# Value rows by way of DRAM in a fused cross-attention and mixture-of-experts kernel

## The chip, the core and the metric

The kernel runs on one core of one Trainium2 chip, as one program of five engines that work side by side: TensorE (PE, with its weight loads as PEld), VectorE (DVE), ScalarE (ACT), GpSimd (POOL) and SyncE (SP), which here only issues DMAs. The metric is the device time of one execution in microseconds (us). All data is float32.

## What is computed

```python
# x [64, 64, 256], ctx [64, 64, 128]; 16 heads of 16; the last 16 context rows are the "dca" rows
def attention(x, y, ...):
    kv_dca = (y[:, -16:] @ Wkv_dca + bkv_dca).reshape(b, 16, 2, H, HD)
    k_dca, v_dca = _ln(kv_dca[:, :, 0], ...), kv_dca[:, :, 1]
    q = _ln((x @ Wq + bq)...)                     # LayerNorm over each head
    k, v = _ln(y[:, :-16] @ Wk + bk ...), y[:, :-16] @ Wv + bv     # the 48 main rows
    return (_attn(q, k, v) + _attn(q, k_dca, v_dca)) @ Wo + bo     # two softmaxes, added
x = x + attention(_layernorm(x), ctx)
x = x + ffn(_layernorm(x))        # 16 experts of 128, top 2 of 4 groups of 4, relu squared,
                                  # plus a shared expert of 512
```

## The kernel before

The 64 batch entries are worked off in 16 groups of four. The two entries of a "pair" are told by b, the two pairs of a group by u. The attention stage runs from the start to 343 us, then come the shared expert, the routing and its scatter, the expert tiles, and the gathering of results. Every engine has its own instruction list, written out by hand: `step(i)` on each engine holds the work of several groups at different depths (on SP the loads of group i, the value placing of group i-3, the stores of group i-5), and semaphores tie the lists together. Each engine works strictly in its written order, and an SP that waits for a semaphore issues nothing that stands behind the wait.

The path of the value rows, by lines of the kernel before:

- Before the groups begin, the dca values of all 64 entries are computed into a staging tile, and `store_dca` (L486) stores them in 16 DMAs of 272 KB to `vd_dram`. The DRAM side of each is indexed [8, 16, 544] (8 blocks of pairs outermost, 16 rows, 2176 B each), the SBUF side has 128 partitions. POOL's first `add_bo` (L666) and the first placing wait for all of them.
- `project_v(g)` on PE (L1129) writes the main values of four entries into PSUM with 96 rows (48 rows of two pairs). `copy_v(g)` on ACT (L785, waits at L796) puts them into `v_pad`, which exists once. So `copy_v(g+1)` must wait until everything that reads `v_pad` for group g is done.
- `place_v(g)` on SP (L498, L500) then issues eight DMAs: four copy 48 rows of 4352 B from `v_pad` into `v_aug` (SBUF to SBUF), four fetch 16 rows of 4352 B from `vd_dram` into `v_aug`. `v_aug` has two buffers. All eight add to the semaphore `s_v`.
- `probs_v(g, u)` on PE (L1198) multiplies the softmax weights by `v_aug`.
- `project_k(g)` on PE (L1119) waits for `copy_v(g-1)`, since keys and values share a PSUM bank. Behind it on PE stand `scores(.., 1)` (L1162), `route` (L1244) and `transpose_xn2` (L1234); `copy_xn2T` on ACT (L785, `xn2T<-ps`) waits for the last of these, and SP's `store_xn2T` (L510) for `copy_xn2T`.

Other DMAs of a step on SP: `load_x` (L455, 256 KB) and `load_y` (L462, two of 48 KB), `store_xn2` (L505, 256 KB within SBUF), `store_xn2T` (L510, two of 128 KB to DRAM), and `zero_slots` (L517, two of 384 KB in each of 16 steps), which fills `slot_x`, the table that POOL scatters rows into after the attention stage. The order on SP within a step was: place_v(i-3), store_xn2(i-5), load_x(i), store_xn2T(i-5), load_y(i), zero_slots(i-3).

Of the kernel before, what the change touches and what calls it, by code (L numbers as in the profile page):

```python
# [91 lines left out]
def xattn_moe(nc, x, ctx, Wq, bq, Wk, bk, Wv, bv, Wkvd, bkvd, qn_w, qn_b, kn_w, kn_b, kd_w, kd_b, Wo, bo,  # L92
              router, e_bias, w_up, w_down, sh_up, sh_down, out):
    stack = ExitStack()
    with stack:
# [13 lines left out]
        vd_dram = [nc.dram_tensor(f"vd_dram{q}", [PAIRS * DCA, 2 * VROW], F32, kind="Internal").ap() for q in range(2)]  # L109
        vd_blocks = [v.rearrange("(u t k) n -> t u k n", u=8, k=DCA) for v in vd_dram]  # L110
# [55 lines left out]
        v_aug = sb("v_aug", [P, 2, 2, 2 * VROW])  # L166

        routing = v_aug[:, :, :, :].rearrange("p a u n -> p (a u n)")
# [57 lines left out]
        v_stage = [v_aug[:, :, :, :].rearrange("p a u n -> p (a u n)").rearrange("p (q n e) -> p q n e", q=2, n=DT),  # L226
# [85 lines left out]
        s_v = sem("v_rows_placed")  # L312
# [132 lines left out]
        def _(sp):  # L445
# [12 lines left out]
            def load_y(g):  # L458
                if g >= 1:
                    sp.wait_ge(s_yT_ps, g)  # L460
                for u in range(2):
                    sp.dma_start(y_in[u * SM:(u + 1) * SM, :, :],  # L462
                                 ctx[4 * g + 2 * u:4 * g + 2 * u + 2, 0:SM, :].rearrange("b k d -> k b d"))\
                        .then_inc(s_y_in, 16)
# [54 lines left out]

            def step(i):  # L520
                if active(i - 3):
                    place_v(i - 3)
                if active(i - 5):
                    store_xn2(i - 5)
                if active(i) and i >= 2:
                    load_x(i)
                if active(i - 5):
                    store_xn2T(i - 5)
                if active(i) and i >= 2:
                    load_y(i)  # L530
                if active(i - 3):
                    zero_slots(i - 3)
# [13 lines left out]
            sp.wait_ge(s_stT, 32 * 4)  # L546
# [4 lines left out]
            sp.wait_ge(s_stT, 32 * GROUPS)  # L551
# [64 lines left out]
        def _(pool):  # L616
# [126 lines left out]
            pool.wait_ge(s_zero, 32 * GROUPS)  # L743
# [39 lines left out]
        def _(act):  # L783
# [3 lines left out]
            def copy_yT(g):  # L787
# [3 lines left out]
                evac(yT[:, :, 0:MR], bank[0][:, 0:2 * MR].rearrange("p (b n) -> p b n", b=2)).then_inc(s_yT, 1)  # L791
# [51 lines left out]
            def main_blocks(g):  # L843
# [4 lines left out]
                src = bank[6][:, 0:SETS * MR].rearrange("p (s u k) -> p s u k", s=SETS, u=2)  # L848
                for j in range(4):
                    dst = k_bd[:, :, :, j, 0:SM].rearrange("p u s k -> p s u k")  # L850
# [22 lines left out]
            def copy_xn2T(g):  # L873
                act.wait_ge(s_x2T_ps, g + 1)
                if g >= 1:
                    act.wait_ge(s_stT, 32 * g)
# [119 lines left out]
            act.wait_ge(s_stT, 32 * GROUPS)  # L996
# [55 lines left out]
        def _(pe):  # L1052
# [60 lines left out]
            def project_k(g):  # L1113
# [4 lines left out]
                for b in range(2):  # L1118
                    last = pe.matmul(bank[5][0:MR, b * D:(b + 1) * D], yT[:, b, 0:MR], wkv_heads[:, 0, :, :],  # L1119
# [3 lines left out]
            def project_v(g):  # L1123
# [4 lines left out]
                for b in range(2):  # L1128
                    last = pe.matmul(bank[5][0:MR, b * D:(b + 1) * D], yT[:, b, 0:MR], wkv_heads[:, 1, :, :],  # L1129
# [22 lines left out]
            def scores(g, u):  # L1152
# [6 lines left out]
                for c in range(KC):  # L1159
                    for r in range(2):  # L1160
                        for b in range(2):
                            last = pe.matmul(score_ps[64 * b:64 * b + 64, r * 512 + c * CW:r * 512 + (c + 1) * CW],  # L1162
                                             qT[64 * r:64 * r + 64, u, c, 64 * b:64 * b + 64],
                                             k_bd[64 * r:64 * r + 64, u, 2 * b + c, :, :].rearrange("p j k -> p (j k)"),
# [21 lines left out]
            def probs_v(g, u):  # L1186

                if u == 0:
                    pe.wait_ge(s_v, 128 * g + 128)
# [650 lines left out]
```

## Time and profile before

| | us |
|---|---|
| three runs, median (lowest to highest) | 670.54 (668.41 to 676.25) |
| the profiled execution, its own time | 663.74 |
| its span, from the first to the last instruction | 662.0 |

The profile is of one execution on the one core. A row of the timeline gives start, duration, engine, line of the kernel, operation, output and inputs, count, and in brackets how long the engine had been idle ahead of it and who released it. SPq is SP's queue of DMA issues: its durations are those of issuing, not of moving the data. A row of the windows view gives the stretch, its length, then for each engine the busy time and count, the granted TensorE clock as a share of full speed (1.0 is 2.4 GHz), the mean busy share of the core's 16 DMA engines, and the GB/s that they moved.

### The profile page before, as it was taken

What the parts mean: (1) busy time and instruction counts of PE and PEld (TensorE: products, weight loads), DVE (VectorE), ACT (ScalarE), POOL (GpSimd) and SP (SyncE); (2) the same over time, 40 slices, a digit from 0 to 9 for tenths busy, and PEclk for the clock granted to TensorE, in tenths of its full rate; (3) what the DMA queues carried; (4) which work ended last, traced back from release to release, by engine and by line L of the source; (5) the groups of instructions that cost most, each with busy time, mean ns of one, the idle gap of its engine ahead of it and who ended that gap; (6) DMA issues with size and microseconds to landing.
All of it is one profiled execution on the core that took longest, in us unless ns stands there. A gap on an engine that the chain in (4) does not pass through costs nothing.

```text
span 662.0 us, 11768 instructions
## 1 busy us (share of the span) xinstructions
PE 518.5 (78%) x3871; PEld 406.8 (61%) x3872; DVE 350.8 (53%) x785; ACT 322.2 (49%) x614; POOL 263.0 (40%) x440
## 2 busy tenths in 40 slices
PE   1657898988979798888888991960399966799977
PEld 1335676766667676667764741850399955695746
DVE  4543777677647667777527780630144423482333
ACT  3416675666757576676725232030266632455140
POOL 2014554254244444444311277277200076504761
PEclk9978999899879899999878995986599997799989
DMA  6256655565545455655730663342367776757444
GB/s 159 62 202 189 173 151 138 154 170 170 156 123 138 134 159 159 159 163 149 202 121 32 205 239 129 134 167 103 129 202 249 232 232 188 207 188 237 153 117 129
DMA packets 81123, 107.62 MB, mean 163 GB/s; under 512 B 8098, under 2 KB 65204, under 8 KB 81076
## 3 DMA queue, kind: packets, MB, share of 16 engines
q1 hardware_dynamic: 70020, 84.07, 43.0%
q0 software_dynamic: 6144, 16.79, 7.8%
q10 hardware_dynamic: 4912, 6.16, 3.0%
q8 instruction: 27, 0.44, 0.3%
q14 instruction: 20, 0.16, 0.1%
HBM read 43.02 MB, written 46.40 MB: 135 GB/s over the span
## 4 chain that ended last, share of the span: by engine, by line
PE 36%; SPq 19%; DMA 11%; another core or an unknown queue 11%; issue 9%; ACT 7%; POOL 5%; ACTq 1%; DVE 1%; POOLq 0%; DVEq 0%
DMA v_aug<-vd_dram 7%; SPq L498 6%; PE ps L1396 5%; PE ps L1384 5%; PE ps L1308 4%; PE ps L1294 4%; SPq L500 4%; PE ps L1162 3%; SPq L486 3%; PE ps L1371 3%; PE ps L1244 2%; PE ps L1119 2%; SPq L517 2%; SPq L462 2%
## 5 line engine op out<-in xcount | busy, mean ns | idle before, releaser
L749 POOL DMA_INDIRECT slot_x<-XN,slot_i x64 | 62.8, 981 | 53.4 <-DVE slot_i L1693 34.5
L675 POOL TENSOR_TENSOR shift<-var,minus 128x2 f32<-128x2 f32 x20 | 3.9, 196 | 192.7 <-ACT root L819 192.7
L1371 PE MATMUL ps<-ident,XN 128*128 128x128 f32 x192 | 29.0, 298 | 42.6 <-ACT XN L785 38.2
L1308 PE MATMUL ps<-sd_sb,hid 128*128 128x256 f32 x256 | 59.4, 395 | 3.4 <-DVE res L1811 3.4
L1294 PE MATMUL ps<-xT_ch,su_sb 128*128 128x512 f32 x128 | 58.2, 611 | 1.5 <-ACT relu L989 1.3
L1308 PEld LDWEIGHTS ps<-sd_sb,hid 128*128 128x128 f32 x256 | 51.1, 200 | 12.8 <-issue 5.2
L1396 PE MATMUL ps<-down_sb,ea 128*128 x192 | 52.9, 426 | 6.9 <-issue 6.9
L1119 PE MATMUL ps<-wkv_sb,yT 128*96 128x256 f32 x64 | 20.3, 446 | 41.6 <-ACT v_pad L785 35.9
L1371 PEld LDWEIGHTS ps<-ident,XN 128*128 128x128 f32 x192 | 24.6, 154 | 46.0 <-issue 37.5
L1396 PEld LDWEIGHTS ps<-down_sb,ea 128*128 128x128 f32 x192 | 39.5, 216 | 13.3 <-issue 7.8
L989 ACT ACTIVATE relu<-ps 128x512 f32<-128x512 f32 x32 | 19.0, 595 | 58.5 <-PE ps L1294 43.2
L1384 PEld LDWEIGHTS ps<-XN,tile_w 128*128 128x128 f32 x384 | 46.2, 197 | 0.8
L1752 DVE COPY ey<-ps 128x512 f32<-128x512 f32 x48 | 30.9, 685 | 29.2 <-PE ps L1396 20.9
L1384 PE MATMUL ps<-XN,tile_w 128*128 128x128 f32 x384 | 46.1, 280 | 0.0
L1505 DVE TENSOR_REDUCE pmax<-ps 128x16 f32<-128x768 f32 x64 | 41.0, 681 | 7.3 <-PE ps L1162 7.2
L1294 PEld LDWEIGHTS ps<-xT_ch,su_sb 128*128 128x128 f32 x128 | 25.1, 198 | 31.4 <-issue 30.4
L785 ACT ACTIVATE tile_w<-up_sb 128x256 f32 x96 | 31.9, 411 | 19.7 <-issue 19.7
L785 ACT ACTIVATE probsT<-ps 128x1024 f32<-128x1024 f32 x32 | 32.4, 1020 | 18.3 <-PE ps L1182 17.8
L1512 DVE TENSOR_TENSOR probs<-ps,pmax 128x768 f32<-128x768 f32 x64 | 40.6, 674 | 0.0
L1162 PE MATMUL ps<-k_bd,qT 64*64 64x256 f32 x512 | 39.0, 424 | 1.1 <-ACT k_bd L851 1.0
L851 ACT ACTIVATE k_bd<-ps,k_b,k_w 128x384 f32<-128x384 f32 x64 | 37.8, 679 | 1.3 <-PE ps L1138 1.0
L1119 PEld LDWEIGHTS ps<-wkv_sb,yT 128*96 128x96 f32 x64 | 10.2, 181 | 45.6 <-issue 30.7
(205 smaller groups left out, 1148.4 us busy)
## 6 DMA issues: line engine op xcount, KB each, us to landing
v_aug<-v_pad SPq DMA_DIRECT2D x64, 204.0 KB, 3.9
slot_x<-zeros SPq DMA_DIRECT2D x32, 384.0 KB, 3.5
XN<-slot_x SPq DMA_DIRECT2D x24, 512.0 KB
slot_y<-ey SPq DMA_DIRECT2D x24, 512.0 KB
v_aug<-vd_dram SPq DMA_DIRECT2D x64, 68.0 KB, 3.8
x_in<-in_x SPq DMA_DIRECT2D x16, 256.0 KB, 2.9
XN<-xn SPq DMA_DIRECT2D x16, 256.0 KB, 2.4
xn2T_dram<-xn2T SPq DMA_DIRECT2D x32, 128.0 KB, 1.9
```

The source lines that it names most:

```text
L498: sp.dma_start(v_aug[64 * q:64 * q + SM, g % 2, u, :], v_pad_rows[u * SM:(u + 1) * SM, q, :])\
L749: pool.indirect_dma_start(slot_x[f][:, :], bass.IndirectOffsetOnAxis(ap=slot_i[:, k, t:t + 1], axis=0), XN2[:, t, :], None).then_inc(s_sca ...
L785: return act.activation(dst, src, ACT.Copy)
L1119: last = pe.matmul(bank[5][0:MR, b * D:(b + 1) * D], yT[:, b, 0:MR], wkv_heads[:, 0, :, :], start=True, stop=True)
L1162: last = pe.matmul(score_ps[64 * b:64 * b + 64, r * 512 + c * CW:r * 512 + (c + 1) * CW], qT[64 * r:64 * r + 64, u, c, 64 * b:64 * b + 64] ...
L1294: last = pe.matmul(ffn_bank[m], su_sb[:, k, m * P:(m + 1) * P], xT_ch[:, j, k, :], start=(k == 0), stop=(k == KC - 1))
L1308: last = pe.matmul(o, hid[:, j, m, t * P:(t + 1) * P], sd_sb[:, m, :], start=(m == 0), stop=(m == NM - 1))
L1371: last = pe.transpose(ffn_bank[2 + j // 2][:, ((j % 2) * KC + k) * P:((j % 2) * KC + k + 1) * P], xt[:, h, j, k * P:(k + 1) * P], ident[:, :])
L1384: last = pe.matmul(ffn_bank[h][:, j * P:(j + 1) * P], tile_w[:, h, j, k * MI:(k + 1) * MI], xtT[:, h, j, k, :], start=(k == 0), stop=(k == ...
L1396: last = pe.matmul(ffn_bank[4 + 2 * h + j // 2][:, (j % 2) * D:(j % 2 + 1) * D], ea[:, h, j * P:(j + 1) * P], down_w[:, bass.ds(offs[j], D ...
L1505: dve.tensor_reduce(pmax[:, u, c, :], score_cols[:, :, lo:hi], AX.X, ALU.max).then_inc(s_max, 1)
L1512: last = dve.tensor_tensor(probs[:, u, :, lo:hi], score_cols[:, :, lo:hi], pmax[:, u, c, :].unsqueeze(2).to_broadcast([P, H, hi - lo]), AL ...
```

## The change

- The dca values and the main values get one common table in DRAM, `v_dram`, indexed [group, q, row, b, u, 544]. A row is one partition of `v_aug`, with 48 main and 16 dca rows for each q.
- `store_dca` writes into that table. Its DRAM side is again [8, 16, 544].
- `store_v(g)` is new: two DMAs, one for each q, from `v_pad_rows[0:96, q, :]` (96 partitions of 4352 B) to `v_dram[g, q, 0:48]`, seen as "b k (u n)", that is [2, 48, 1088]. `copy_v(g+1)` now waits for them (semaphore `s_vst`).
- `place_v(g)` becomes one DMA of 128 partitions with 8704 B each, issued after `s_vst` has shown that the stores of the group landed.
- `load_y` becomes one DMA of 128 partitions (all 64 context rows), with b and u swapped in everything that follows from it: transposes, key blocks, slices of `v_aug`. `store_xn2T` becomes one DMA.
- `zero_slots` runs in the eight steps 8 to 15, with one DMA of 1536 KB in each.
- The order within a step on SP is now load_x(i), load_y(i), place_v(i-3), store_xn2(i-5), store_xn2T(i-5), store_v(i-2), zero_slots(i-8).

The core of the diff (hunks left out are the same swap of b and u, and semaphore counts that follow from the merging):

```diff
@@ -106,8 +106,8 @@
         pv_ps = [ps[:, 6:8, 0:4 * PVW], ps[:, 0:2, 0:4 * PVW]]
 
 
-        vd_dram = [nc.dram_tensor(f"vd_dram{q}", [PAIRS * DCA, 2 * VROW], F32, kind="Internal").ap() for q in range(2)]
-        vd_blocks = [v.rearrange("(u t k) n -> t u k n", u=8, k=DCA) for v in vd_dram]
+        v_dram = nc.dram_tensor("v_dram", [GROUPS, 2, SK, 2, 2, VROW], F32, kind="Internal").ap()
+        v_dca_rows = v_dram.rearrange("(v w) q r b u n -> w b u q v r n", w=2)
         xn2T_dram = nc.dram_tensor("xn2T_dram", [KC, P, NB * SQ], F32, kind="Internal").ap()
         slot_x = [nc.dram_tensor(f"slot_x{f}", [SLOTS, D], F32, kind="Internal").ap() for f in range(2)]
         slot_y = [nc.dram_tensor(f"slot_y{f}", [SLOTS, D], F32, kind="Internal").ap() for f in range(2)]
...
@@ -458,10 +459,8 @@
             def load_y(g):
                 if g >= 1:
                     sp.wait_ge(s_yT_ps, g)
-                for u in range(2):
-                    sp.dma_start(y_in[u * SM:(u + 1) * SM, :, :],
-                                 ctx[4 * g + 2 * u:4 * g + 2 * u + 2, 0:SM, :].rearrange("b k d -> k b d"))\
-                        .then_inc(s_y_in, 16)
+                sp.dma_start(y_in[:, :, :], ctx[4 * g:4 * g + 4, :, :].rearrange("(u b) k d -> (b k) u d", b=2))\
+                    .then_inc(s_y_in, 16)
 
             load_x(0)
             load_y(0)
...
@@ -481,24 +480,27 @@
             def store_dca():
 
                 for n in range(2 * DT):
+                    t, b = n // 2, n % 2
                     sp.wait_ge(d_v, n + 1)
                     for q in range(2):
-                        sp.dma_start(vd_blocks[q][n // 2, :, :, (n % 2) * VROW:(n % 2 + 1) * VROW],
-                                     v_stage[n // DT][:, q, n % DT, :]).then_inc(d_vst, 16)
+                        sp.dma_start(v_dca_rows[t // 2, b, t % 2, q, :, SM:SK, :], v_stage[n // DT][:, q, n % DT, :])\
+                            .then_inc(d_vst, 16)
+
+            def store_v(g):
+
+                sp.wait_ge(s_vp, g + 1)
+                for q in range(2):
+                    sp.dma_start(v_dram[g, q, 0:SM, :, :, :].rearrange("k b u n -> b k (u n)"), v_pad_rows[0:MR, q, :])\
+                        .then_inc(s_vst, 16)
 
             def place_v(g):
-
                 if g == 0:
                     sp.wait_ge(d_vst, 16 * 4 * DT)
-                sp.wait_ge(s_vp, g + 1)
+                sp.wait_ge(s_vst, 32 * (g + 1))
                 if g >= 2:
                     sp.wait_ge(s_pv_ps, 2 * g - 2)
-                for q in range(2):
-                    for u in range(2):
-                        sp.dma_start(v_aug[64 * q:64 * q + SM, g % 2, u, :], v_pad_rows[u * SM:(u + 1) * SM, q, :])\
-                            .then_inc(s_v, 16)
-                        sp.dma_start(v_aug[64 * q + SM:64 * q + SK, g % 2, u, :],
-                                     vd_dram[q][2 * DCA * g + DCA * u:2 * DCA * g + DCA * (u + 1), :]).then_inc(s_v, 16)
+                sp.dma_start(v_aug[:, g % 2, :, :, :], v_dram[g, :, :, :, :, :].rearrange("q r b u n -> (q r) b u n"))\
+                    .then_inc(s_v[g % 2], 16)
 
             def store_xn2(g):
                 sp.wait_ge(s_xn2, g + 1)
...
@@ -506,30 +508,28 @@
 
             def store_xn2T(g):
                 sp.wait_ge(s_x2T, g + 1)
-                for k in range(KC):
-                    sp.dma_start(xn2T_dram[k, :, 256 * g:256 * g + 256],
-                                 xn2T[:, k, :, :].rearrange("p u n -> p (u n)")).then_inc(s_stT, 16)
-
-            def zero_slots(g):
-
-                rows = SLOTS // GROUPS
-                for f in range(2):
-                    sp.dma_start(slot_x[f][rows * g:rows * g + rows, :].rearrange("(t p) d -> p t d", p=P),
-                                 zeros[:, :].unsqueeze(1).to_broadcast([P, rows // P, D])).then_inc(s_zero, 16)
+                sp.dma_start(xn2T_dram[:, :, 256 * g:256 * g + 256].rearrange("k p n -> p k n"),
+                             xn2T[:, :, :, :].rearrange("p k u n -> p k (u n)")).then_inc(s_stT, 16)
+
+            def zero_slots(n):
+
+                rows = SLOTS // 4
+                sp.dma_start(slot_x[n // 4][rows * (n % 4):rows * (n % 4 + 1), :].rearrange("(t p) d -> p t d", p=P),
+                             zeros[:, :].unsqueeze(1).to_broadcast([P, rows // P, D])).then_inc(s_zero, 16)
 
             def step(i):
+                if active(i):
+                    load_x(i)
+                    load_y(i)
                 if active(i - 3):
                     place_v(i - 3)
                 if active(i - 5):
                     store_xn2(i - 5)
-                if active(i) and i >= 2:
-                    load_x(i)
-                if active(i - 5):
                     store_xn2T(i - 5)
-                if active(i) and i >= 2:
-                    load_y(i)
-                if active(i - 3):
-                    zero_slots(i - 3)
+                if active(i - 2):
+                    store_v(i - 2)
+                if 8 <= i < 16:
+                    zero_slots(i - 8)
 
             def load_chunks(i):
                 for j in range(2):
...
@@ -740,7 +740,7 @@
                 step(i)
 
 
-            pool.wait_ge(s_zero, 32 * GROUPS)
+            pool.wait_ge(s_zero, 16 * 8)
             pool.wait_ge(s_stx, 16 * GROUPS)
             for f in range(2):
                 pool.wait_ge(s_slot, f + 1)
...
@@ -799,7 +800,7 @@
             def copy_v(g):
                 act.wait_ge(s_v_ps, g + 1)
                 if g >= 1:
-                    act.wait_ge(s_v, 128 * g)
+                    act.wait_ge(s_vst, 32 * g)
                 else:
                     act.wait_ge(s_v1, 5)
                 evac(v_pad_heads[0:MR, :, :, 0:HD], bank[5][0:MR, :].rearrange("p (h q d) -> p q h d", q=2, d=HD))\
...
@@ -1083,11 +1084,11 @@
             last.then_inc(s_prep_ps, 1)
 
             def transpose_y(g):
-                pe.wait_ge(s_y_in, 32 * g + 32)
+                pe.wait_ge(s_y_in, 16 * g + 16)
                 if g >= 3:
                     pe.wait_ge(s_pT, 2 * g - 4)
-                for b in range(2):
-                    last = pe.transpose(bank[0][:, b * MR:(b + 1) * MR], y_in[0:MR, b, :], ident[0:MR, 0:MR])
+                for u in range(2):
+                    last = pe.transpose(bank[0][:, u * P:(u + 1) * P], y_in[:, u, :], ident[:, :])
                 last.then_inc(s_yT_ps, 1)
 
             def transpose_x(g):
...
@@ -1186,7 +1187,7 @@
             def probs_v(g, u):
 
                 if u == 0:
-                    pe.wait_ge(s_v, 128 * g + 128)
+                    pe.wait_ge(s_v[g % 2], 16 * (g // 2 + 1))
                 elif active(g + 3):
                     pe.wait_ge(s_yT, g + 4)
                 pe.wait_ge(s_pT, 2 * g + (u + 1))
...
@@ -1197,8 +1198,7 @@
                             for b in range(2):
                                 last = pe.matmul(pv_ps[u][64 * b:64 * b + 64, c, hp * PVW:(hp + 1) * PVW],
                                                  probsT[:, u, r, n * P + 64 * b:n * P + 64 * b + 64],
-                                                 v_aug[:, g % 2, u, b * VROW + (4 * c + hp) * PVW:
-                                                       b * VROW + (4 * c + hp + 1) * PVW],
+                                                 v_aug[:, g % 2, b, u, (4 * c + hp) * PVW:(4 * c + hp + 1) * PVW],
                                                  start=True, stop=True)
                 last.then_inc(s_pv_ps, 1)
 
```

## Rows read from the trace of the kernel before

**Rows 1.** The page: busy us, share of the span and instructions of each engine
```profile
PE 518.5 (78%) x3871; PEld 406.8 (61%) x3872; DVE 350.8 (53%) x785; ACT 322.2 (49%) x614; POOL 263.0 (40%) x440
```

**Rows 2.** Waits of the whole span: engine, line, releaser, us in total, times, longest
```profile
ACT v_pad L785 <- DMA v_aug<-vd_dram: 42.2, 15, 4.8
...
PE ps L1119 <- ACT v_pad L785: 35.9, 13, 6.6
...
DVE bn L1444 <- DMA x_in<-in_x: 24.7, 12, 3.8
```

**Rows 3.** Timeline of SP's queue, one group in the middle
```profile
120.83 0.69 SPq L498 DMA_DIRECT2D v_aug<-v_pad  x1
...
126.38 0.58 SPq L500 DMA_DIRECT2D v_aug<-vd_dram  x1
...
134.95 0.82 SPq L510 DMA_DIRECT2D xn2T_dram<-xn2T  x2
135.82 1.04 SPq L462 DMA_DIRECT2D y_in<-in_ctx  x2
136.90 0.96 SPq L517 DMA_DIRECT2D slot_x<-zeros  x2
```

**Rows 4.** Timeline of ACT: value copies and the xn2T copies behind them
```profile
110.88 0.60 ACT L785 ACTIVATE v_pad<-ps 96x512 f32<-96x512 f32 x1 [4.19 <-DMA v_aug<-vd_dram]
117.30 0.60 ACT L785 ACTIVATE xn2T<-ps 128x512 f32<-128x512 f32 x1 [0.74 <-PE ps L1234]
129.97 0.60 ACT L785 ACTIVATE v_pad<-ps 96x512 f32<-96x512 f32 x1 [1.96 <-DMA v_aug<-vd_dram]
134.33 0.60 ACT L785 ACTIVATE xn2T<-ps 128x512 f32<-128x512 f32 x1 [0.28 <-PE ps L1234]
...
223.41 0.60 ACT L785 ACTIVATE v_pad<-ps 96x512 f32<-96x512 f32 x1 [4.52 <-DMA v_aug<-vd_dram]
229.73 0.60 ACT L785 ACTIVATE xn2T<-ps 128x512 f32<-128x512 f32 x1 [0.73 <-PE ps L1234]
...
311.13 0.60 ACT L785 ACTIVATE v_pad<-ps 96x512 f32<-96x512 f32 x1 [2.89 <-DMA v_aug<-vd_dram]
314.46 0.60 ACT L785 ACTIVATE xn2T<-ps 128x512 f32<-128x512 f32 x1 [0.73 <-PE ps L1234]
```

**Rows 5.** Timeline of PE: one group, and the last probs_v
```profile
130.72 1.07 PE L1119 MATMUL ps<-wkv_sb,yT 128*96 128x256 f32 x4 [1.03 <-ACT v_pad L785]
...
143.40 2.12 PE L1198 MATMUL ps<-v_aug,probsT 128*64 128x68 f32 x64
...
336.35 2.12 PE L1198 MATMUL ps<-v_aug,probsT 128*64 128x68 f32 x64 [0.33 <-ACT probsT L785]
```

**Rows 6.** The chain of waits while the dca values are stored
```profile
28.58 0.59 SPq L486
...
45.22 1.26 SPq L486
...
46.52 8.94 DMA vd_dram<-X
```

**Rows 7.** Windows: dca stores alone, with loads beside them, placings, the clock after a wait
```profile
43.00:47.00 4.00, 0.81 (x5) 0.45 (x3) 2.61 (x8) 0.77 (x2) 1.34 (x5) 0.69 0.53 200
50.00:55.00 5.00, 4.58 (x19) 3.99 (x20) 0.69 (x1) 2.34 (x5) 1.91 (x2) 0.52 0.90 311
121.00:127.00 6.00, 6.00 (x51) 4.91 (x50) 4.45 (x11) 4.31 (x6) 0.00 (x0) 1.00 0.96 260
...
486.00:500.00 14.00, 14.00 (x106) 13.36 (x106) 6.26 (x10) 8.57 (x22) 0.00 (x0) 1.00 0.81 254
...
224.00:229.00 5.00, 4.84 (x30) 3.42 (x31) 1.98 (x3) 3.13 (x7) 2.67 (x6) 0.64 0.25 79
```

**Rows 8.** The page's DMA issues: count, KB each, median us from issue to landing
```profile
XN<-xn SPq DMA_DIRECT2D x16, 256.0 KB, 2.4
```

**Rows 9.** Timeline of DVE: the statistics of x in the same group
```profile
136.42 0.75 DVE L1444 BATCH_NORM_STATS2 bn<-x_in 128x6 f32<-128x256 f32 x2 [2.25 <-DMA x_in<-in_x]
```

More of the change, by code:

```diff
@@ L164, in xattn_moe @@
         desc = sb("desc", [P, 1, E])
-        v_aug = sb("v_aug", [P, 2, 2, 2 * VROW])
-        routing = v_aug[:, :, :, :].rearrange("p a u n -> p (a u n)")
+        v_aug = sb("v_aug", [P, 2, 2, 2, VROW])
+        routing = v_aug[:, :, :, :, :].rearrange("p a b u n -> p (a b u n)")
         def routing_part(first, n):
@@ L225, in xattn_moe @@
         kn_d = XN2[:, 4 * DT:6 * DT, :].rearrange("p (t b) d -> p t b d", b=2)
-        v_stage = [v_aug[:, :, :, :].rearrange("p a u n -> p (a u n)").rearrange("p (q n e) -> p q n e", q=2, n=DT),
+        v_stage = [routing.rearrange("p (q n e) -> p q n e", q=2, n=DT),
                    X2[:, 2 * DT:2 * DT + 4 * VROW // 128, :].rearrange("p n d -> p (n d)")[:, 0:2 * DT * VROW]
@@ L311, in xattn_moe @@
         s_v1 = sem("v_padding_ready")
-        s_v = sem("v_rows_placed")
+        s_vst = sem("v_rows_stored")
+        s_v = [sem(f"v_rows_placed{n}") for n in range(2)]
         s_s_ps = sem("scores_in_psum")
@@ L545, in _ @@
                 step(i)
-            sp.wait_ge(s_stT, 32 * 4)
+            sp.wait_ge(s_stT, 16 * 4)
             load_chunks(0)
             step(GROUPS + 4)
-            sp.wait_ge(s_stT, 32 * GROUPS)
+            sp.wait_ge(s_stT, 16 * GROUPS)
             sp.wait_ge(s_stx, 16 * GROUPS)
@@ L790, in copy_yT @@
                     act.wait_ge(s_v_ps, g)
-                evac(yT[:, :, 0:MR], bank[0][:, 0:2 * MR].rearrange("p (b n) -> p b n", b=2)).then_inc(s_yT, 1)
+                evac(yT[:, :, 0:MR].rearrange("p u (b k) -> p u b k", b=2),
+                     bank[0][:, 0:2 * P].rearrange("p (u b k) -> p u b k", u=2, b=2)[:, :, :, 0:SM]).then_inc(s_yT, 1)
             def copy_xT(g):
@@ L847, in main_blocks @@
                     act.wait_ge(s_s_ps, 2 * g)
-                src = bank[6][:, 0:SETS * MR].rearrange("p (s u k) -> p s u k", s=SETS, u=2)
+                src = bank[6][:, 0:SETS * MR].rearrange("p (s k) -> p s k", k=SM)
                 for j in range(4):
-                    dst = k_bd[:, :, :, j, 0:SM].rearrange("p u s k -> p s u k")
+                    dst = k_bd[:, :, :, j, 0:SM].rearrange("p u s k -> p (u s) k")
                     last = act.activation(dst, src, ACT.Identity, bias=k_b4[:, j:j + 1], scale=k_w4[:, j:j + 1])
@@ L875, in copy_xn2T @@
                 if g >= 1:
-                    act.wait_ge(s_stT, 32 * g)
+                    act.wait_ge(s_stT, 16 * g)
                 evac(xn2T[:, :, :, :].rearrange("p k u n -> p u k n"),
@@ L995, in _ @@
             shared_step(0)
-            act.wait_ge(s_stT, 32 * GROUPS)
+            act.wait_ge(s_stT, 16 * GROUPS)
             act.wait_ge(s_stx, 16 * GROUPS)
@@ L1117, in project_k @@
                     pe.wait_ge(s_vp, g)
-                for b in range(2):
-                    last = pe.matmul(bank[5][0:MR, b * D:(b + 1) * D], yT[:, b, 0:MR], wkv_heads[:, 0, :, :],
+                for u in range(2):
+                    last = pe.matmul(bank[5][0:MR, u * D:(u + 1) * D], yT[:, u, 0:MR], wkv_heads[:, 0, :, :],
                                      start=True, stop=True)
@@ L1127, in project_v @@
                     pe.wait_ge(s_pT, 2 * g - 3)
-                for b in range(2):
-                    last = pe.matmul(bank[5][0:MR, b * D:(b + 1) * D], yT[:, b, 0:MR], wkv_heads[:, 1, :, :],
+                for u in range(2):
+                    last = pe.matmul(bank[5][0:MR, u * D:(u + 1) * D], yT[:, u, 0:MR], wkv_heads[:, 1, :, :],
                                      start=True, stop=True)
@@ L1163, in scores @@
                                              qT[64 * r:64 * r + 64, u, c, 64 * b:64 * b + 64],
-                                             k_bd[64 * r:64 * r + 64, u, 2 * b + c, :, :].rearrange("p j k -> p (j k)"),
+                                             k_bd[64 * r:64 * r + 64, u, 2 * c + b, :, :].rearrange("p j k -> p (j k)"),
                                              start=True, stop=True)
@@ L1329, in _ @@
                     for c in range(KC):
-                        last = pe.transpose(dca_bank[t][:, (b * KC + c) * P:(b * KC + c + 1) * P],
+                        last = pe.transpose(dca_bank[t][:, (2 * c + b) * P:(2 * c + b + 1) * P],
                                             kn_d[:, t, b, c * P:(c + 1) * P], ident[:, :])
```

## The prediction

> **What bounds the kernel now.** I read the page first [rows 1]: no engine is full over the span of 662.0 us, PE is busiest with 78%. Then the waits, since the attention stage is a ring of short instructions on five engines: ACT waits 42.2 us in 15 places for the last placing of values, PE waits 35.9 us at L1119 for ACT's copy of the values, and DVE 24.7 us for x [rows 2]. So the placing is on the path. Its cycle is seen in the timelines. ACT copies the values of a group at 129.97 and ends the xn2T copy 4.96 us later, at 134.93 [rows 4]. SP was waiting for exactly that and issues xn2T at 134.95, then y, the zeros, and the eight placings [rows 3]; those eight take from 120.83 to 126.96, 6.1 us of issuing, and land some 3 us later, when ACT copies the next group. From 110.88 to 311.13 there are 11 such rounds [rows 4]: 18.2 us each. PE needs less: from its first instruction behind the wait (130.72) to the end of probs_v (143.40 + 2.12 = 145.52) it runs without a gap for 14.8 us [rows 5].
>
> **The change, part by part.**
>
> *Eight placings leave the ring.* `copy_v(g+1)` waits no more for them but for the two stores. By itself this gives back ACT's 42.2 us, of which PE sees 35.9 [rows 2].
>
> *Two stores come in, and they are the heart of the case.* The question is how many of the 16 DMA engines they use. The nearest DMAs are the dca stores, 272 KB each, whose DRAM side has 8 as outermost dimension and whose SBUF side has 128 partitions. In a stretch in which nothing but their queue runs (43 to 47 us) the busy share is 0.53 at 200 GB/s [rows 7]: half of the engines, 8 of 16, at 200/8 = 25 GB/s each. It wasn't the issuing that held them back: the last one had been issued by 46.5 and landed 8.94 us later [rows 6], so some 7 us of work were still queued when the issuing ended. Nor was it the memory: as soon as other loads run beside them, the share is 0.90 and the rate 311 GB/s [rows 7]. And consecutive ones used the same 8 engines, or with several queued the share would have gone up. Placings, with 48 or 16 rows outermost, reach a share of 0.96 [rows 7]. I read this as: a DMA uses as many engines as its outermost dimensions on both sides can be dealt out to. The new stores have 2 ("b") outermost in DRAM and 96 partitions in SBUF. That makes two engines, and the same two for both stores and every group.
> The Trainium skill says the same more sharply ("DMA: Bandwidth & Descriptors", section "Why a DMA increments its semaphore by 16 and not by 1"): the engine count is the largest number up to 16 that divides both outermost sizes, and it is the lowest-numbered engines that are taken; by it 8 and 128 give 8, which the trace bears out, and 2 and 96 give 2.
> Price: both stores of a group move 2 x 96 x 4352 B = 836 KB. On two engines at 25 GB/s each that is 16.6 us; on eight, at 200 GB/s, 4.2 us. Around the data comes a fixed part: the 256 KB store of xn lands after 2.4 us [rows 8], of which at 16 x 25 GB/s 0.65 us are data, so 1.75 us. Stores landed: 18.35 us after the issue.
>
> *The new ring.* T is the issue of the stores of a group. Landed and ACT's next copy: T + 18.35. From there to the end of the xn2T copy: 4.96 us at full clock; where ACT had waited over 4 us, it was 117.90 - 110.88 = 7.0 and 230.33 - 223.41 = 6.9 us [rows 4], with a granted clock of 0.64 in the latter [rows 7], near the lower of the two levels (1.2 and 2.4 GHz) for much of it: PE had been idle ahead of it. The wait will now be longer every time, so I take 6.9. Then the one xn2T DMA, 0.4 to 0.5 us of issuing (0.82 for two, [rows 3]), and the next stores: 18.35 + 6.9 + 0.5 = 25.75 us per round against 18.2. Bounds: 23.8 at full clock; and if the two engines ran only at the 21 to 17 GB/s that all 16 show when every one is busy with mixed traffic (311/14.4 and 260/15.4, [rows 7]), the data would take 19.3 to 24.6 us and the round 28.5 to 33.8.
>
> *Other traffic on the two engines.* Each also carries a sixteenth of everything else in a round: x 262 KB, y 131, the new load 1114, xn 262, xn2T 262, in all 2031 KB. At 313 GB/s for all 16 (254/0.81, [rows 7]) that is 6.5 us, in all 23.1 us, just under 25.75: hidden. In the eight steps with zeros 1573 KB come on top, 5.0 us: 16.6 + 6.5 + 5.0 = 28.1 us, over 25.75, so there the two engines themselves set the round. Bounds for this: 25.75 (if the rest went at 402 GB/s) and 16.6 + 3605/260 = 30.5.
>
> *The one load per group.* 1114 KB, 3.6 us of data and 1.75 around it. It is issued as soon as the stores landed, together with ACT's copy; PE needs it some 13 us later at probs_v (143.40 against 130.72, [rows 5]). Hidden, except for the last group. If the stores were quick it would be hidden as well.
>
> *Waits on SP.* Behind `place_v`'s new wait for the stores stand the xn and xn2T stores and the next `store_v`; all three need ACT's copy chain, which waits for the same stores. x and y are now ahead of the placing, but on the two engines behind the stores: they land within about 1 us of ACT's copy, and DVE asks for x some 4 us after that copy (136.42 less 2.25 of idle time, against 129.97, [rows 4, 9]). So DVE's 24.7 us go, at no gain here. The second store may take SP long to issue (the dca stores went from 0.59 to 1.26 us each, [rows 6]); bounds 0.6 and 8.3 us, but whatever stands behind it waits for the same two engines: 0.
>
> *Merged DMAs.* y, xn2T and zeros save about 0.5 + 0.4 + 0.9 us ([rows 3], halves of the pairs and all of the zeros outside their eight steps) of SP's issuing per group; the SP is not the limit then, 0 (up to 1.8 a round if it were). The y transposes have 128 in place of 96 rows, two instructions per group, and key blocks are reordered without a change in count: 0, at most 0.2 us a round either way. The dca stores stay as they are. After the attention stage nothing changes; POOL's wait for the zeros lies far behind step 15.
>
> **The sum.** The dca stores end at 55.5 [rows 6]. They use the same first engines, so the stores of group 0 land 16.6 us and a little later, near 73, and ACT copies group 1. Groups 2 and 3 have no xn2T chain yet: 19.2 us each, 111.4. Group 4 adds the first chain: 25.75, 137.1. Groups 5 to 7: 3 x 25.75, to 214.4. Groups 8 to 15: 8 x 28.1 = 224.8, to 439.2. It was 311.13 [rows 4]: 128.1 us later. Tail: before, the last probs_v started 25.2 us after the last copy (336.35, [rows 5]). Now 3.9 us (311.13 to 315.06, [rows 4]) and 0.5 to the stores, up to 1 more at the low clock, 18.35 to land, 5.4 for the load: 28.9, so 3.7 us more. In all +131.8. 663.74 + 131.8 = 795.5 us for an execution like the profiled one. The three runs lay 4.7 to 12.5 us above that execution, their median 6.8; since another profiled or timed execution may fall on either side, I add half of that: 799.
>
> **The rivals.**
> *The stores spread over 8 to 16 engines.* For it: the change makes fewer and larger DMAs, and the SP's issue pace of the dca stores (272 KB in about 1.3 us, 209 GB/s) happens to match their 200 GB/s, so one could hold the pace, not the engines, responsible. Against it: the 7 us of queue at the end and the immediate rise to 0.90. Then 836 KB take 2.1 to 4.2 us, landed after 3.9 to 6 us, while ACT has 13 us between its xn2T copy and the next value copy (18.2 less 4.96). The placing's wait goes and PE's own 14.8 us, with some low clock 15.3, set the round: 12 rounds (the 11 and the one ahead of them) x 2.9 = 35 us less, 629 us profiled, 634 as a median. This is the faster side; it decides from 4 engines on (836/100 = 8.4 us, a round of 15.6 to 17.5).
> The Trainium skill's rule for large transfers (same page, "Measured": batch DMAs to at least 1 MiB) speaks for this rival; the row with the 272 KB stores at half the engines speaks against size being all that counts.
> *The two stores on two different pairs of engines.* They would run side by side: 8.3 + 0.6 + 1.75 + 4.96 + 0.5 = 16.1 us a round, 2.1 less than now: 640 to 650. Against it: the share of 0.53 with many stores queued.
> *The two engines are slower than one alone*, at 21 GB/s and worse: 15 rounds x 2.7 us or more on top, 840 and up. For it: the mixed traffic shows such rates; against it: in the dca stretch 25 GB/s held, and the 14 other engines will be mostly idle.
>
> **How the numbers follow.** Two engines at about the rate taken: 0.77. Two engines, much slower (above 850): 0.06. Spread: 0.11. Two pairs: 0.04. No change to speak of, by gains and losses that cancel: 0.02. So slower 0.83, same 0.02 (within 1%, about what a measurement can tell from no change), faster 0.15. The likeliest case alone reaches from 770 to 850: rounds at the lower bounds take 4 x 1.95 + 8 x 2.35 = 27 us off, data at 21 GB/s puts 15 x 2.7 = 40 on, and a slower rest in the steps with zeros 8 x 2.4 = 19, of which I take half. The range has to leave out at most 2 in 10: 745 to 855.
>
> **What would show it.** Right: ACT waits some 9 us, 15 times, at its value copy, now for the stores of `v_pad`; the store's time to landing is 18 us and more; the DMA share in the attention slices drops to 2 to 4 tenths; the first load of `xT_ch` starts near 475 instead of 343 us; rounds are longer in the steps with zeros. Wrong: stores that land within 6 us, a full PE in the attention stage, and rounds of 15 us.

## The result, and the profile after

The changed kernel takes 799.7 us as a median of 10 runs (794.7 to 803.6), against 669.5 for the kernel before in the same runs: a ratio of 1.2005, 95% interval 1.1946 to 1.2063. The profiled execution took 794.3 us with a span of 792.6.

The page of the kernel after, its first part, answers to [rows 1]. PE runs the same number of matmuls, is busy 24.9 us longer with them, since many ran at a lower clock (below), and fills a smaller share of a longer span:

```profile
PE 543.4 (69%) x3871; PEld 418.5 (53%) x3872; DVE 351.3 (44%) x785; ACT 323.9 (41%) x614; POOL 263.8 (33%) x440
```

The waits of its whole span (engine, line, releaser, us in total, times, longest) answer to [rows 2]:

```profile
ACT v_pad L785 <- DMA v_dram<-v_pad: 150.1, 15, 11.8
DVE k_sb L1494 <- PE ps L1120: 145.9, 15, 13.1
PE ps L1120 <- ACT v_pad L785: 134.8, 15, 12.0
```

ACT's wait at its value copy went from 42.2 to 150.1 us, again 15 times, and has a new releaser: the stores. DVE and PE hand the same wait on. DVE's waits for x fell from 24.7 to 4.0 us.

How many engines carry the stores is read from a window in which nothing else moves (152 to 160 us of the kernel after; the last two columns are DMA share and GB/s), as in [rows 7]:

```profile
152.00:160.00 8.00, 7.14 (x109) 5.64 (x107) 7.11 (x16) 4.24 (x7) 2.46 (x7) 1.00 0.13 52
```

0.13 is two engines of 16 (0.125), and 52 GB/s is 26 for each. The stores of both q are on their way in this window; on two different pairs of engines the share would have been 0.25. The page's DMA issues (count, KB each, median us to landing) show what other transfers took:

```profile
v_aug<-v_dram SPq DMA_DIRECT2D x16, 1088.0 KB, 6.9
...
slot_x<-zeros SPq DMA_DIRECT2D x8, 1536.0 KB, 22.3
...
x_in<-in_x SPq DMA_DIRECT2D x16, 256.0 KB, 9.4
XN<-xn SPq DMA_DIRECT2D x16, 256.0 KB, 5.4
```

The x load of the kernel before, in its page:

```profile
x_in<-in_x SPq DMA_DIRECT2D x16, 256.0 KB, 2.9
```

The load of 1088 KB, issued after the stores have landed, takes 6.9 us. The x load of a quarter of that size takes 9.4, where it took 2.9, since it is issued while the stores are still moving (at 160.42, with the stores landing at 167.84) and a share of it has to go through their two engines. The 5.4 us of xn (2.4 before [rows 8]) are not such a case: xn is issued behind the load of 1088 KB, after the stores have landed. The one of 170.95, in a group without zeros, landed after 2.6 us, and with quick stores (the first experiment below) the median is 7.5.

One round of the ring, from the chain of the kernel after (start, us, what):

```profile
149.64 18.20 DMA v_dram<-v_pad
...
167.92 0.61 ACT v_pad L785
168.53 0.14 issue
168.66 1.99 PE ps L1120 x4
170.66 1.92 PE ps L1163 x16
172.57 1.30 PE ps L1244 x8
173.87 0.50 PE ps L1234 x4
...
174.39 0.61 ACT xn2T L785
...
175.01 0.37 SPq L511
...
175.43 0.62 SPq L493
176.05 0.04 issue
176.09 18.62 DMA v_dram<-v_pad
```

From copy to copy (167.92 to 194.79) 26.9 us pass, and 18.6 of them are the stores. L1120 takes 1.99 us here and 1.07 before [rows 5]: PE had been idle, and its granted clock is 0.50 over these 1.99 us (168.66 to 170.65), the lower of the two levels.

ACT's value copies show the rounds of different depth:

```profile
73.25 0.60 ACT L785 ACTIVATE v_pad<-ps 96x512 f32<-96x512 f32 x1 [10.87 <-DMA v_dram<-v_pad]
94.91 0.60 ACT L785 ACTIVATE v_pad<-ps 96x512 f32<-96x512 f32 x1 [8.87 <-DMA v_dram<-v_pad]
...
142.12 0.60 ACT L785 ACTIVATE v_pad<-ps 96x512 f32<-96x512 f32 x1 [10.43 <-DMA v_dram<-v_pad]
...
222.64 0.60 ACT L785 ACTIVATE v_pad<-ps 96x512 f32<-96x512 f32 x1 [8.28 <-DMA v_dram<-v_pad]
...
440.75 0.60 ACT L785 ACTIVATE v_pad<-ps 96x512 f32<-96x512 f32 x1 [10.78 <-DMA v_dram<-v_pad]
```

These are groups 1, 2, 4, 7 and 15. The last stands at 440.75 and stood at 311.13 [rows 4]. The first xT_ch load, which ends the attention stage, was issued at 476.65 (343.03 before); what follows it took 316.0 us (319.0 before). So the attention stage has all of the loss, 133.6 us, and 3 us came back later.

### The profile page after: what moved, and what is told of

Its sections match the earlier page's. It is cut to its first block, busy times and chain, and to the rows that moved or that the text cites. A ratio compares the mean times of both kernels' runs of the same rounds, so it can differ in the third digit from the quotient of the medians.

```text
span 792.6 us, 11632 instructions
## 1 busy us (share of the span) xinstructions
PE 543.4 (69%) x3871; PEld 418.5 (53%) x3872; DVE 351.3 (44%) x785; ACT 323.9 (41%) x614; POOL 263.8 (33%) x440
## 4 chain that ended last, share of the span: by engine, by line
DMA 41%; PE 32%; another core or an unknown queue 7%; issue 6%; SPq 5%; ACT 4%; POOL 2%; ACTq 1%; DVE 1%; POOLq 0%; DVEq 0%
DMA v_dram<-v_pad 39%; PE ps L1308 6%; PE ps L1384 4%; PE ps L1396 4%; PE ps L1294 4%; PE ps L1120 3%; PE ps L1163 3%; SPq L486 2%; PE ps L1371 2%; PE ps L1244 2%; POOL kdT L766 1%; PE ps L1234 1%; SPq L493 1%; PE ps L1065 1%
## 5 line engine op out<-in xcount | busy, mean ns | idle before, releaser
L1120 PE MATMUL ps<-wkv_sb,yT 128*96 128x256 f32 x64 | 31.9, 654 | 140.4 <-ACT v_pad L785 134.8
L1120 PEld LDWEIGHTS ps<-wkv_sb,yT 128*96 128x96 f32 x64 | 15.3, 270 | 147.1 <-issue 130.0
L1494 DVE TENSOR_TENSOR k_sb<-ps,bkv_sb 96x512 f32<-96x512 f32 x16 | 11.0, 686 | 145.9 <-PE ps L1120 145.9
L785 ACT ACTIVATE v_pad<-ps 96x512 f32<-96x512 f32 x16 | 9.6, 599 | 150.1 <-DMA v_dram<-v_pad 150.1
L1308 PE MATMUL ps<-sd_sb,hid 128*128 128x256 f32 x256 | 62.0, 404 | 9.7 <-issue 6.1
L718 POOL TENSOR_TENSOR k_bd<-kdT,quad 128x128 f32<-128x128 f32 x64 | 23.5, 400 | 123.8 <-PE ps L1163 119.4
L1294 PE MATMUL ps<-xT_ch,su_sb 128*128 128x512 f32 x128 | 56.1, 593 | 2.8 <-DMA xT_ch<-xn2T_dram 1.5
L1384 PE MATMUL ps<-XN,tile_w 128*128 128x128 f32 x384 | 48.2, 284 | 5.7 <-ACT XN L785 5.0
L1163 PE MATMUL ps<-k_bd,qT 64*64 64x256 f32 x512 | 47.0, 496 | 1.1 <-ACT k_bd L852 1.0
L1371 PE MATMUL ps<-ident,XN 128*128 128x128 f32 x192 | 29.1, 298 | 21.5 <-ACT XN L785 18.6
L785 ACT ACTIVATE tile_w<-up_sb 128x256 f32 x96 | 31.9, 412 | 21.6 <-issue 21.6
L1199 PE MATMUL ps<-v_aug,probsT 128*64 128x68 f32 x1024 | 35.4, 229 | 7.7 <-DMA v_aug<-v_dram 7.7
```

The costliest lines, as they stand in the source:

```text
L785: return act.activation(dst, src, ACT.Copy)
L1120: last = pe.matmul(bank[5][0:MR, u * D:(u + 1) * D], yT[:, u, 0:MR], wkv_heads[:, 0, :, :], start=True, stop=True)
L1199: last = pe.matmul(pv_ps[u][64 * b:64 * b + 64, c, hp * PVW:(hp + 1) * PVW], probsT[:, u, r, n * P + 64 * b:n * P + 64 * b + 64], v_aug[:, ...
L1294: last = pe.matmul(ffn_bank[m], su_sb[:, k, m * P:(m + 1) * P], xT_ch[:, j, k, :], start=(k == 0), stop=(k == KC - 1))
L1308: last = pe.matmul(o, hid[:, j, m, t * P:(t + 1) * P], sd_sb[:, m, :], start=(m == 0), stop=(m == NM - 1))
L1371: last = pe.transpose(ffn_bank[2 + j // 2][:, ((j % 2) * KC + k) * P:((j % 2) * KC + k + 1) * P], xt[:, h, j, k * P:(k + 1) * P], ident[:, :])
```

## The experiments

**Four stores with 48 rows outermost (e1).** Same bytes, same table, same waits, two more DMAs per group.

```diff
-                for q in range(2):
-                    sp.dma_start(v_dram[g, q, 0:SM, :, :, :].rearrange("k b u n -> b k (u n)"), v_pad_rows[0:MR, q, :])\
-                        .then_inc(s_vst, 16)
+                for q in range(2):
+                    for b in range(2):
+                        sp.dma_start(v_dram[g, q, 0:SM, b, :, :].rearrange("k u n -> k (u n)"),
+                                     v_pad_rows[b * SM:(b + 1) * SM, q, :]).then_inc(s_vst, 16)
```

> Each of the two stores of a group is cut in two, so that 48 rows are outermost on both sides; bytes, table and waits stay. Theory (the outermost 2 confined the stores to two engines): stores land within 4 to 6 us of issue, ACT's wait for them goes, PE sets the round at about 15.5 us, 620 to 650 us in all. Rival (the way through DRAM is slow by itself, whatever the engines): the wait stays, 760 us or more.

Measured: 626.3 us, ratio to the kernel before 0.937 (0.929 to 0.945). The page's DMA issues and a window over eight rounds of this kernel:

```profile
v_dram<-v_pad SPq DMA_DIRECT2D x64, 204.0 KB, 5.8
```
```profile
60.00:180.00 120.00, 112.95 (x1235) 89.10 (x1228) 95.00 (x208) 91.17 (x158) 60.23 (x118) 1.00 0.67 209
```

The stores land after 5.8 us, ACT waits for them 8.8 us from 60 to 320 us instead of 150.1 in all, PE is busy 113 of 120 us at a granted clock of 1.00. The way through DRAM was not slow, and the change's idea was sound: between ACT's copies of groups 4 and 15, rounds are (273.53 - 104.97)/11 = 15.3 us, against 18.2 before.

**Two stores with the rows interleaved (e3).** This leaves number and size of the DMAs as in the changed kernel. Row 2k + b of `v_pad` now holds row k of entry b, which makes (k, b) one dimension of 96 on the DRAM side.

```diff
-                    sp.dma_start(v_dram[g, q, 0:SM, :, :, :].rearrange("k b u n -> b k (u n)"), v_pad_rows[0:MR, q, :])\
+                    sp.dma_start(v_dram[g, q, 0:SM, :, :, :].rearrange("k b u n -> (k b) (u n)"), v_pad_rows[0:MR, q, :])\
...
-                evac(yT[:, :, 0:MR].rearrange("p u (b k) -> p u b k", b=2),
+                evac(yT[:, :, 0:MR].rearrange("p u (k b) -> p u b k", b=2),
...
-                src = bank[6][:, 0:SETS * MR].rearrange("p (s k) -> p s k", k=SM)
+                src = bank[6][:, 0:SETS * MR].rearrange("p (s k b) -> p s b k", s=SETS, b=2)
...
-                    dst = k_bd[:, :, :, j, 0:SM].rearrange("p u s k -> p (u s) k")
+                    dst = k_bd[:, :, :, j, 0:SM].rearrange("p u (c b) k -> p (u c) b k", b=2)
```

> Two stores as in the changed kernel, of the same size, but the rows of the two batch entries are interleaved in v_pad (row = 2k + b), so that the DRAM side is 96 rows outermost. ACT's copies of yT and of the key blocks are strided differently. Theory (outermost size decides): as e1, 620 to 650 us. Rival (the number or size of the DMAs mattered, two of 408 KB being slower than four of 204): near 799 us, with e1 fast.

Measured: 630.6 us, ratio 0.946 (0.937 to 0.954). Its DMA issues:

```profile
v_dram<-v_pad SPq DMA_DIRECT2D x32, 408.0 KB, 7.3
```

32 DMAs of 408 KB as in the changed kernel, and they land after 7.3 us instead of over 18. Of the stores nothing but the order of the rows, and with it the outermost size, was changed. In this order the rows of a store also lie one behind the other in DRAM, without gaps; the four stores of e1 kept the gaps and were quick too. So neither the number and size of the DMAs nor the gaps were the cause: the two runs together leave the outermost size.

**One store cut, one left (e2).**

```diff
-                for q in range(2):
-                    sp.dma_start(v_dram[g, q, 0:SM, :, :, :].rearrange("k b u n -> b k (u n)"), v_pad_rows[0:MR, q, :])\
-                        .then_inc(s_vst, 16)
+                sp.dma_start(v_dram[g, 0, 0:SM, :, :, :].rearrange("k b u n -> b k (u n)"), v_pad_rows[0:MR, 0, :])\
+                    .then_inc(s_vst, 16)
+                for b in range(2):
+                    sp.dma_start(v_dram[g, 1, 0:SM, b, :, :].rearrange("k u n -> k (u n)"),
+                                 v_pad_rows[b * SM:(b + 1) * SM, 1, :]).then_inc(s_vst, 16)
```

> Only the store of q = 1 is cut in two with 48 rows outermost, the one of q = 0 stays at 2 outermost. Theory (both stores share the same two engines): the two engines now move half, 8.3 us, plus about 1 us as their share of the other half; landed some 11 us after issue, rounds of 26.8 - 7.5 = 19.3 us, 680 to 700 us. Rival (the two stores were on two different pairs, side by side): landing stays at 18 us and the time near 799.

Measured: 685.1 us (one run). Two of ACT's copies of this kernel:

```profile
136.58 0.60 ACT L787 ACTIVATE v_pad<-ps 96x512 f32<-96x512 f32 x1 [3.98 <-DMA v_dram<-v_pad]
155.02 0.60 ACT L787 ACTIVATE v_pad<-ps 96x512 f32<-96x512 f32 x1 [4.53 <-DMA v_dram<-v_pad]
```

The round is 18.4 us here and 19.5 for the one ahead of it, 20.4 at the median in the steps with zeros. With half of the bytes taken off the two engines, some 8 us left the round, as much as that half had taken (8.3 us), and 115 us left the whole: the two stores of a group had shared one pair of engines. Taking off the other half as well (e1, e3) gave only 54 to 59 us more, since PE's own work sets the round then.

**The rest of the change alone (e4).** The kernel before, with this order and these merged DMAs; y and the eight placings stay.

```diff
             def step(i):
                 if active(i - 3):
                     place_v(i - 3)
+                if active(i):
+                    load_x(i)
+                    load_y(i)
                 if active(i - 5):
                     store_xn2(i - 5)
-                if active(i) and i >= 2:
-                    load_x(i)
-                if active(i - 5):
                     store_xn2T(i - 5)
-                if active(i) and i >= 2:
-                    load_y(i)
-                if active(i - 3):
-                    zero_slots(i - 3)
+                if 8 <= i < 16:
+                    zero_slots(i - 8)
```

> The kernel before with the rest of the change: x and y loads ahead, xn2T as one DMA, zeros in eight steps of 1536 KB; y and the placing of the values as before. Theory (the value stores are all of the loss): 655 to 680 us, ratio 0.98 to 1.01. Rival (the zeros in big pieces, or the order, cost a part): above 690 us.

Measured: 670.9 us, ratio 0.9998 (0.994 to 1.005). So the rest of the change, without the value stores, doesn't lose time. But the equal total hides two changes that cancel. ACT's copies of groups 4 to 7:

```profile
104.94 0.60 ACT L781 ACTIVATE v_pad<-ps 96x512 f32<-96x512 f32 x1
119.99 0.59 ACT L781 ACTIVATE v_pad<-ps 96x512 f32<-96x512 f32 x1
135.19 0.59 ACT L781 ACTIVATE v_pad<-ps 96x512 f32<-96x512 f32 x1
155.43 0.60 ACT L781 ACTIVATE v_pad<-ps 96x512 f32<-96x512 f32 x1 [4.92 <-DMA v_aug<-vd_dram]
```

Without zeros the rounds are 15.1 and 15.2 us, with the eight placings still there, and ACT doesn't wait for them: SP issues the placings right behind xn2T, with neither y nor zeros between (at 126.63 in this kernel; before, y and zeros took 2.0 us of SP between the two [rows 3]). In the eight steps with 1536 KB of zeros the rounds are 18.5 to 22.0 us. So the waits for the placing before the change were in part waits for what SP issued and the engines moved ahead of it; how much the zeros and how much y had of them, and what the old placing would give with the zeros moved out of the stage, no run shows. Merging y was not tried by itself.

**The stores issued by ACT (f1).** They follow its copy at once; SP's `store_v` is gone.

```diff
                     .then_inc(s_vp, 1)
+                act.wait_ge(s_vp, g + 1)
+                for q in range(2):
+                    act.dma_start(v_dram[g, q, 0:SM, :, :, :].rearrange("k b u n -> b k (u n)"), v_pad_rows[0:MR, q, :])\
+                        .then_inc(s_vst, 16)
```

> The changed kernel, but ACT issues the two stores itself, right behind its copy; they stay two outermost. The 6.9 us chain from the copy to the stores is out of the ring. Theory (two engines, the same ones for ACT's queue): both stores 0.6 + 0.6 + 1.75 + 16.6 = 19.6 us a round as the chain, but the two engines carry 23.1 us a round without zeros and 28.1 with: rounds of 23 and 27 to 28, 750 to 775 us. If the two engines are not as full as the prediction had them: rounds of 20 to 22, 700 to 730 us. Rival (ACT's queue has engines of its own): the loads would no longer queue behind the stores, rounds under 20 us, below 700 us.

Measured: 771.5 us (one run). Its copies of groups 4 and 5, ahead of the zeros, and the last two, past them, are 22.8 us apart:

```profile
141.29 0.60 ACT L780 ACTIVATE v_pad<-ps 96x512 f32<-96x512 f32 x1 [8.28 <-DMA v_dram<-v_pad]
164.06 0.60 ACT L780 ACTIVATE v_pad<-ps 96x512 f32<-96x512 f32 x1 [3.32 <-DMA v_dram<-v_pad]
...
394.21 0.60 ACT L780 ACTIVATE v_pad<-ps 96x512 f32<-96x512 f32 x1 [7.00 <-DMA v_dram<-v_pad]
417.06 0.60 ACT L780 ACTIVATE v_pad<-ps 96x512 f32<-96x512 f32 x1 [6.89 <-DMA v_dram<-v_pad]
```

The round behind these first two, still without zeros, took 25.1 us (164.06 to 189.14), and why is open. The eight with zeros (issued at 197.61 to 377.40) took 25.0 to 26.7, 25.5 at the median. From 154 to 163 us, with hardly anything but the stores, the DMA share is 0.14: stores from ACT's queue use two engines as well, and the x load still takes 7.0 us at the median. Engines of its own for ACT's queue would have given rounds under 20 us; instead the stores share theirs with SP's loads. With the chain out of the ring, the round is near what the two engines were taken to carry: 22.8 without zeros (the prediction had 23.1), but 25.5 with them, not 28.1. No single rate for the other traffic gives both. By the prediction's far bound, 402 GB/s, the load with zeros would be 16.6 + (2031 + 1573 KB)/402 GB/s = 25.6 us, which fits, but without them 16.6 + 2031/402 = 21.7, which doesn't. So what the other traffic costs in the two engines stays open.

**The zeros in steps 2 to 9 (f2).**

```diff
-                if 8 <= i < 16:
-                    zero_slots(i - 8)
+                if 2 <= i < 10:
+                    zero_slots(i - 2)
```

> The changed kernel with the eight zero DMAs in steps 2 to 9 in place of 8 to 15. Theory of the prediction (in steps with zeros the two engines set the round, 28.1 us, elsewhere the chain, 25.8): the last rounds shrink to about 26 us, those around groups 4 to 8 grow to 28. Rival, after the profile of the changed kernel (the chain sets the round everywhere, 26.9 us): all rounds from group 4 on 26 to 27.5 us, with or without zeros. In all 790 to 805 us either way.

Measured: 809.4 us (one run), above the 790 to 805 expected. The first copies, for which the chain is still short, moved from 21.6 to 24.1 and 24.5 us apart (73.26, 97.39, 121.91). Two of the late ones:

```profile
365.94 0.60 ACT L785 ACTIVATE v_pad<-ps 96x512 f32<-96x512 f32 x1 [9.36 <-DMA v_dram<-v_pad]
393.37 0.60 ACT L785 ACTIVATE v_pad<-ps 96x512 f32<-96x512 f32 x1 [9.43 <-DMA v_dram<-v_pad]
```

From group 4 on all rounds are 26.4 to 27.9 us, the last four, now without zeros, 27.4 each. So in the changed kernel the chain sets the late rounds, with zeros or without; the prediction's switch to the engines in steps 8 to 15 did not happen.

**The zeros spread over 16 steps, on the kernel with interleaved rows (f3).**

```diff
-                if 8 <= i < 16:
-                    zero_slots(i - 8)
+                if active(i - 3):
+                    zero_slots(i - 3)
```

(with `zero_slots` as before the change, two DMAs of 384 KB)

> The kernel with interleaved rows (fast stores), with the zeros in two DMAs of 384 KB in each of 16 steps, as before the change. If the big zero DMAs cost something through the DMA share of 0.76 in steps 8 to 15: 3 to 8 us faster than with interleaved rows alone (about 622 to 627 us). If PE's work alone sets the rounds: within 3 us of it, 628 to 634 us.

Measured: 631.3 us, ratio 0.950 (0.942 to 0.957), the same as with the zeros gathered (0.946, 0.937 to 0.954). With fast stores the zeros' place makes no difference that these runs can tell.

**The dca rows interleaved as well (f5),** on the kernel with interleaved rows.

```diff
-            for u in range(8):
-                sp.dma_start(y_d[u * DCA:(u + 1) * DCA, :, :],
-                             ctx[8 * u:8 * u + 8, SM:SK, :].rearrange("n k d -> k n d")).then_inc(d_in, 16)
+            sp.dma_start(y_d[:, :, :], ctx[:, SM:SK, :].rearrange("(u n) k d -> k u n d", u=8)).then_inc(d_in, 16)
...
-                        sp.dma_start(v_dca_rows[t // 2, b, t % 2, q, :, SM:SK, :], v_stage[n // DT][:, q, n % DT, :])\
+                        sp.dma_start(v_dca_rows[t // 2, b, t % 2, q, :, SM:SK, :].rearrange("v r n -> r v n"), v_stage[n // DT][:, q, n % DT, :])\
...
-                                   dca_bank[t].rearrange("p (s u k) -> p u s k", s=SETS, u=8), ACT.Identity,
+                                   dca_bank[t].rearrange("p (s k u) -> p u s k", s=SETS, u=8), ACT.Identity,
```

> Interleaved value rows as in e3, and in addition the dca rows in the order row * 8 + block, so that the 16 dca stores have 16 outermost in DRAM and 128 partitions on the other side; the eight loads of dca context rows become one. Theory (outermost size decides, 16 engines instead of 8): the stores are no longer bound by the engines, each issue takes some 0.6 instead of 1.3 us, the last lands by 42 to 46 instead of 55 us, and the whole is 4 to 9 us faster than e3. Rival (the issuing of SP paced the dca stores at 1.3 us each): the issue pace and the landing stay, no gain.

Measured: 628.5 us, ratio 0.946 (0.937 to 0.956). A window over these stores, and SP's issuing of the second eight:

```profile
30.00:40.00 10.00, 7.33 (x24) 5.68 (x24) 3.96 (x11) 1.32 (x4) 0.00 (x0) 0.67 0.98 339
```
```profile
32.64 6.45 SPq L484 DMA_DIRECT2D v_dram<-X  x8
```

The share is 0.98 at 339 GB/s, where it was 0.53 at 200 [rows 7], with the same number of DMAs of the same size; the eight issues took 6.45 us instead of 10.67 before the change and 10.45 in e3. So 16 outermost gives 16 engines, and the pace of the issuing had followed the engines. But the time stayed within what can be told from the run without it: the 4 to 9 us expected did not come. SP was through 8 us earlier and then waited; ACT's first value copy moved by 0.9 us only (48.68 to 47.81), since PE and DVE still work on the first rows then. The dca stores were not what ended last there.

## Why the prediction was right

- **How many engines the stores use**, the step on which all hung: two, and the same two for both stores of a group. Shown by the share of 0.13, by the four stores and the interleaved rows, and by the cut of one store. The Trainium skill's rule ("DMA: Bandwidth & Descriptors", section "Why a DMA increments its semaphore by 16 and not by 1") is the largest number up to 16 that divides both outermost sizes. The traces agree in four cases: 8 and 128 gave 8 engines, 2 and 96 gave 2, 16 and 128 gave all 16 (share 0.98), and stores of 96 and 96 landed in less than half of the time of 2 and 96. "As many engines as the smaller outermost size, up to 16" would have given the same in all four, and no run tells the two rules apart. That it is always the lowest-numbered engines, no view here shows.
- **The price of the stores**, 18.35 us to landing: 18.9 in the chain from the start of the first issue (148.96 to 167.84). I had left out that the second store is issued 0.6 us after the first.
- **The round without zeros**, 25.75 us: 25.8, 26.9 and 27.9, a mean of 26.8 over groups 4 to 7. From copy to the issue of the stores 7.6 us pass at the mean instead of 7.4, and from there to the next copy 19.2 instead of 18.35.
- **The round with zeros**, 28.1 us: (440.75 - 222.64)/8 = 27.3. Here the mechanism was wrong: I had the two engines as the bound. The chain set these rounds too, as the run with early zeros shows (27.4 each for the last rounds, without zeros): 7.6 us to the issue of the stores, as without zeros, and 19.65 instead of 19.2 from there to the copy. The term that was too big is the time of the other traffic in the two engines, 6.5 + 5.0 us at 313 GB/s; what it is, is open (see the stores issued by ACT). The mechanism of the rounds without zeros held throughout.
- **Groups 1 to 3**, 19.2 us a round: 21.7 and 21.5. The one load per group is issued ahead of the stores there (73.22 and 73.87 us), and from the issue of the stores to the next copy 21.0 and 20.9 us pass, where it is 18.9 in group 3, whose load had landed before its stores were issued. I had costed that load at nothing, with PE as the only one who waits for it; what was queued behind it was the next store. The prediction's own sum for the two engines would have found most of it, had I used it there: 16.6 us and x, y and the load, 1507 KB at 313 GB/s, are 21.4.
- **These errors cancelled.** ACT's copy of group 4 stood at 142.1 (predicted 137.1), of group 7 at 222.6 (214.4), of group 15 at 440.75 (439.2). That 799 and 799.7 agree so closely is luck in part; 1 us in each of 15 rounds would be 15 us.
- **The tail**: the last probs_v waited 7.7 us for its load and started at 470.59, 29.8 us after the last copy; before it was 25.2 [rows 4, 5]. So 4.6 us more; predicted 3.7. Behind the attention stage 3 us came back, which the prediction had at nothing.
- **The merged and moved DMAs** at 0: in the changed kernel SP waits for the stores, and what it issues in between has room. The kernel with the rest of the change alone has a ratio of 0.9998, but by a gain and a loss that cancel, so that run doesn't show each part to be free. For the place of the zeros with fast stores, f3 shows it.
- **The rival of spread stores**, 629 us profiled and 634 as a median: that is what the two repairs gave (626 and 631). It was a good price for a case that did not occur.
- **Long issues on SP.** I had foreseen that the second store might take SP up to 8.3 us to issue, at no cost. It took 0.6 at the median; it was x that took long, 4.0 to 7.2 us in seven of the steps with zeros and 0.38 in the steps ahead of them. It cost nothing, but only just: in the timeline of the kernel after, y's issue ended at 304.22 and the placing's wait at 305.21:

```profile
296.40 7.09 SPq L456 DMA_DIRECT2D x_in<-in_x  x1
303.53 0.69 SPq L462 DMA_DIRECT2D y_in<-in_ctx  x1
305.21 0.34 SPq L502 DMA_DIRECT2D v_aug<-v_dram  x1
```

## What to carry to other kernels

Before counting the bytes and the number of DMAs, look at the outermost dimension of both sides: a store with a leading dimension of 2 ran on two engines of 16 and made the whole kernel a fifth slower, and reordering the rows so that the outermost size is 96 gave the width back with the same DMAs. In a trace the number of engines is the busy share times 16, in a stretch in which only that transfer runs. And a narrow transfer is felt by wide ones issued while it runs (x took 9.4 us instead of 2.9), since part of them has to go through its few engines; issuing it from another queue doesn't get around that (7.0). Last, a total that stays the same can hide a gain and a loss: the rest of the change alone took 670.9 us, with rounds of 15 us in one part of the stage and of 20 in the other. So compare rounds, not only totals.

## What was not expected of the hardware

- PE's granted clock followed how busy the ring kept it: over 60 to 343 us it was 0.93 before and 0.79 after, and with the four fast stores 0.98 over 60 to 300 us. So a wait costs more than its length: the chain behind it is slower too (L1120 1.99 against 1.07 us).
- The issuing of a DMA can take SP several us: an x load took 7.09 us, and 0.38 ahead of the steps with zeros. In seven of the steps in which the two-engine stores and then 1536 KB of zeros had been issued on SP's queue, x took 4.0 to 7.2 us; with the stores on ACT's queue, or with one of the two stores cut, it took 0.37 to 0.39 beside the same zeros. What it is that was full, no view shows.
- An engine moved 25 to 26 GB/s whether two of them worked (52 GB/s) or eight (200); with all 16 on the same dca stores it was 21 to 22 (339 GB/s at a share of 0.98).
